# Four instead of six buffers of exponentials between ScalarE and the attention's value products

**Trace summary.** The page is one execution under the profiler, slowest core; times in us unless marked ns, Lnnn a source line. Parts: engine busy times, 40 slices in busy tenths (PEclk is TensorE's granted clock), DMA queues, the critical chain, the costliest instruction groups (busy, mean ns, idle before and its releaser), DMA issues. The chain is left out here.

```text
span 1494.4 us, 25326 instructions
## 1 busy us (share of the span) xinstructions
PE 1151.8 (77%) x7838; PEld 669.9 (45%) x7839; DVE 855.4 (57%) x3185; ACT 461.3 (31%) x813; POOL 757.2 (51%) x939
## 2 busy tenths in 40 slices
PE   0248899888889889879889879850598899999980
PEld 0114464553563653653653633510354555555540
DVE  8754385764775865766765754443444454455542
ACT  5102316216216216216126115210132333333330
POOL 1510066576577576576575574766133444444440
PEclk9957999999999999999999889985799999999995
DMA  9161543943943944944844734545999999777769
GB/s 336 54 120 35 115 164 124 279 155 104 289 146 113 288 139 117 282 154 106 263 141 109 246 123 162 179 140 186 388 358 354 247 285 215 129 136 134 136 95 341
DMA packets 137203, 279.85 MB, mean 187 GB/s; under 512 B 15118, under 2 KB 50646, under 8 KB 136603
## 3 DMA queue, kind: packets, MB, share of 16 engines
q1 hardware_dynamic: 73738, 120.97, 27.4%
q10 hardware_dynamic: 44304, 115.09, 22.8%
q0 software_dynamic: 19072, 42.68, 14.5%
HBM read 174.75 MB, written 117.32 MB: 195 GB/s over the span
## 5 line engine op out<-in xcount | busy, mean ns | idle before, releaser
L1711 PE MATMUL bank<-ring,xT 128*128 x1140 | 217.6, 328 | 17.5 <-issue 15.6
L1063 DVE CUSTOM_DVE_ANT_0 probs<-bank,mask_q 128x256 f16<-128x256 f32 x512 | 189.7, 419 | 57.1 <-issue 55.3
L469 POOL TENSOR_TENSOR w_out<-w_raw,w_out 128x512 f16<-128x512 f32 (+1 forms) x192 | 187.7, 1005 | 5.2
L1632 POOL DMA_INDIRECT acc_dram<-y,index x95 | 148.2, 1560 | 30.2 <-issue 21.3
L775 PE MATMUL bank<-k_stack,q_stack 65*128 65x256 f16 x512 | 112.6, 306 | 60.5 <-DVE row_max L1063 38.2
L1711 PEld LDWEIGHTS bank<-ring,xT 128*128 128x128 f16 x1140 | 107.3, 97 | 100.7 <-issue 58.3
L569 ACT ACTIVATE probs<-bank 128x1024 f32<-128x1024 f32 x128 | 127.8, 1024 | 79.1 <-PE bank L797 78.8
L1631 POOL TENSOR_TENSOR last_nothing<-ones 1x1 f16<-1x1 f16 x95 | 18.8, 198 | 213.3 <-ACT y L1663 119.4
L442 POOL TENSOR_TENSOR rstd<-var_eps,neg_half 128x1 f32<-128x1 f32 x48 | 26.6, 554 | 185.3 <-DVE var_eps L1095 185.3
L1742 PE MATMUL bank<-ring,hT 128*128 x475 | 118.0, 379 | 0.5 <-DVE hT L1875 0.5
L794 PE MATMUL bank<-mask_k,ident 128*128 128x512 f16 x256 | 99.9, 390 | 16.0 <-DMA q_stack<-m_dram 10.8
(11 more groups left out here) (239 smaller groups left out, 2176.4 us busy)
## 6 DMA issues: line engine op xcount, KB each, us to landing
w_dram<-w_out ACTq DMA_DIRECT2D x66, 640.0 KB, 3.6
ring<-w_dram SPq DMA_DIRECT2D x32, 1280.0 KB, 11.0
x_rows<-xs_dram ACTq DMA_DIRECT2D x95, 264.0 KB, 3.7
w_raw<-gu ACTq DMA_DIRECT2D x64, 384.0 KB, 5.0
xs_dram<-zeros_dram SPq DMA_DIRECT2D x8, 1056.0 KB, 16.0
q_stack<-q_dram SPq DMA_DIRECT2D x32, 256.0 KB, 8.1
w_raw<-da ACTq DMA_DIRECT2D x32, 256.0 KB, 5.3
w_raw<-db ACTq DMA_DIRECT2D x64, 128.0 KB
```

Source lines behind the costliest of these rows:

```text
L469: ins = pool.tensor_tensor(dst, src, high, ALU.subtract)
L1063: last = dve.tensor_tensor_reduce(out=biased_scores[:, 2 * (u % 2) + r], in0=bank[:, 6 + u % 2, r * SEQ:(r + 1) * SEQ], in1=mask_q[:, qt, ...
L1632: pool.indirect_dma_start(out=acc_dram[u % 2], out_offset=bass.IndirectOffsetOnAxis(ap=index[:, u], axis=0), in_=y32[:, u % XBUFS, :], in_ ...
L1711: last = pe.matmul(bank[:, 2 + u % 2, 0:GU], xT[:, u % XBUFS, lp, ft, :], columns(slot, ft // 2, rp, ft % 2 * GU, GU), start=(ft == 0 and ...
```

**Timings so far.**

- time, median of 3 runs: 1491.64 us (1488.3 to 1493.28)
- the profiled execution's own time: 1496.14 us
- its span: 1494.4 us
- mean granted TensorE clock: 0.917
- TensorE matmul busy: 1151.8 us (77%)
- VectorE busy: 855.4 us (57%)
- ScalarE busy: 461.3 us (31%)
- GpSimd busy: 757.2 us (51%)
- exponentials on ScalarE (L569): 128 of 1024 ns
- value products on TensorE (L831): 512 matmuls

**Reference program.**

```python
def _L0_xattn_ref(X, encoder_output, causal_mask, padding_mask, Wq, bq, Wk, bk, Wv, bv, Wo, bo):
    ...
    scores = jnp.einsum('bgrqd,bgkd->bgrqk', q, k) / jnp.sqrt(jnp.float32(HD))
    scores = jnp.where(causal_mask[None, None, None, :, :], -jnp.inf, scores)
    scores = jnp.where(padding_mask[:, None, None, None, :], -jnp.inf, scores)
    w = jax.nn.softmax(scores, axis=-1)
    out = jnp.einsum('bgrqk,bgkd->bgrqd', w, v)
    out = out.reshape(b, H, LQ, HD).transpose(0, 2, 1, 3).reshape(b, LQ, HID)
    return out @ Wo.T + bo
```

**Patch.**

`PROBS` is the number of buffers of `probs`, each 1024 elements of 4 bytes in each partition. It stands in the allocation, in the wait of the exponentials, and in the choice of the buffer on both engines.

```diff
-    PROBS = 6
+    PROBS = 4
```

**Estimate beforehand.** TensorE was taken as the bound where the change acts. Seven steps at 2.25 us give 15.8 us, plus some 2 to 3 us in the first row, together about 18 us: 1509.5 us, range 1502 to 1515 us.

**Outcome.** Run time went up by 1.8%.

With four buffers the kernel takes 1519.62 us (median of 4, 1512.72 to 1524.36) against 1492.46 us with six: a ratio of 1.0182, 95% interval 1.0152 to 1.0211. It is 27 us slower; the top of the forecast range was 1515 us. The span of the profiled execution went from 1494.4 to 1519.7 us, and its mean granted TensorE clock from 0.917 to 0.907.

What follows compares the result with a forecast made beforehand.

Steps and rivals of the forecast that it cites:

- the first row: The row with attention alone: pays some 2 to 3 us for the same two waits.
- Unit 4: ScalarE exponentials held until the first value product ends: start 1 us later, absorbed by work queued on TensorE.
- Unit 8: ScalarE exponentials held until the second value product ends: TensorE's next scores wait, about 1.05 us lost.
- Unit 12: ScalarE exponentials held by the third value product, router copies behind: 2.25 us later at the logits, first 1.05 us included.
- TensorE's clock: No term in the sum; counter-case: less busy TensorE keeps full clock longer, about 1493 us; within 0.3% had chance 0.07.

**Why the prediction was wrong.**

The prediction said 1509.5 us, from 1502 to 1515, and slower; the kernel took 1519.62 us. Its sum was 15.8 us of waits in the seven steps that have a router part and an attention part, and 2 to 3 us in the first row. The direction and the places were right, and a whole term was missing.

**Unit 4, whose exponential must now wait for the first value product, expected to be delayed and absorbed: right.** From the first to the second product TensorE takes 11.50 us a step with six and with four buffers.

**Unit 8, whose exponential must now wait for the second value product, expected to cost 1.05 us before the scores of unit 10: right in place, close in size.** The wait is 1.15 us, and 21.5 instead of 13.0 us pass in seven steps between the second product and unit 10. The prediction missed that 0.4 us a step comes back before the third product. With this wait alone put into the kernel with six buffers, it took 1501.82 against 1493.73 us.

**Unit 12, which must now wait for the third value product, and the router's two copies behind it, expected to bring the delay at the router's logits to 2.25 us in all: right in place, slightly too large.** From the second product to the logits a step takes 11.66 instead of 9.66 us, so 2.0 us. The seven steps lose 13.5 us in waits, where 15.8 were forecast. TensorE had finished the copies' input before the third product began at 483.04, yet they started at 485.95, right behind unit 12. The Trainium skill, in "TensorE: Matmul & The Clock Gate", in the table at its head, calls the queue of ScalarE a strict FIFO, and this trace agrees. With four buffers and the copies moved ahead of unit 12 the kernel took 1492.77 instead of 1519.62 us.

**The first row, expected to pay 2 to 3 us for the same two waits: too large, and offset elsewhere.** From its second to its third product it took 6.8 us instead of 5.1, so 1.7 us. But from the transpose of its row maxima to the output product it took 46.1 us with six and 46.0 us with four buffers, because the stretch up to the first product and the product itself were shorter, with fewer matmuls at half clock. Whether that hangs on the buffers was not tried.

**TensorE's clock, for which the sum had no term, and which the prediction named only as likelier to stay at full speed if TensorE was less busy: this is the step that failed.** Behind the longer wait before the logits (1.97 us instead of 0.79) the granted clock fell to 1.2 GHz in six of seven steps. Score matmuls of 512 columns then took 0.63 instead of 0.38 us, and in three of the six steps the slow stretch reached the fourth value product, which took 3.2 to 3.4 us instead of 1.92. That makes 12.5 us in seven steps between the logits and the attention's output product, nearly as much as the waits themselves. The fall comes from the wait: with four buffers and the wait filled by repeated score matmuls, the logits came exactly as late, 4.87 us behind the third product, the clock stayed at 2.4 GHz in all seven steps, and the kernel took 1513.16 us with more work in it. The Trainium skill names the same two levels, in "TensorE: Matmul & The Clock Gate", section "Wait — 56ns, not 53.3ns?", with starts 426.7 and 215.7 ns apart at 512 columns; this trace has 0.42 and 0.22 us.

The kernel before already shows such a fall, in its first row:

```profile
134.98 0.38 PE L794 MATMUL bank<-mask_k,ident 128*128 128x512 f16 x1 [1.93 <-DVE q L1050]
...
137.53 0.63 PE L797 MATMUL bank<-q_stack,k_stack 68*128 68x512 f16 x1
```

A wait of 1.93 us is followed within 3 us by matmuls at half clock. These rows could have priced the missing term.

So the main cause of the 27 us: with four buffers the exponential of unit 12 waits for the third value product and holds up the router's copies, which stand behind it in ScalarE's order. TensorE waits 1.2 us longer for the logits in each of seven steps and then, in six of them, runs its next matmuls at half clock. With that wait of unit 12 alone the kernel with six buffers took 1507.96 us, 14.2 more; with the wait of unit 8 alone 8.1 more; and with four buffers and only the copies moved ahead of unit 12 the loss was gone, at 1492.77 us. The same move gains 5 us with six buffers (1487.78 us), so a cost of four buffers, 4 us by the medians and 2.5 by the ratios, remains in that run. Its trace still has the wait at unit 10; the intervals of the two ratios overlap.

What stays open is how often the clock fell in the executions without a trace. It fell in six of seven steps in one execution with four buffers and in four of seven in one with unit 12 alone. The others have only a mean clock of the whole execution: 0.905 to 0.913 with four buffers, 0.915 to 0.919 with the wait filled, and 0.914 to 0.924 in the 38 of the kernel with six buffers. Open is also whether the wait at unit 10 makes the fall behind the logits more frequent, and so why the two waits alone add to 22 us and not to 27.

**What to carry to other kernels.**

The number of buffers matters through one question: which instruction now waits for which release, and what stands behind it in the same engine's order. Five buffers cost 0.2%, four cost 1.8%, and over half of that came through two copies that use no such buffer; before buying memory back, look whether work that others wait for can stand ahead of the instruction that waits. When a change adds a wait in front of TensorE, price the wait and then the matmuls right behind it at the lower clock as well, by a stretch of the same trace that shows both speeds.

**What the runs showed of the hardware that was not expected.**

A wait of 1.97 to 2.02 us before a group of small matmuls (24 of 32 columns in 0.77 us) was followed by half clock in ten of fourteen steps in two kernels, one traced execution of each. With the same matmuls behind a wait of 0.77 to 0.79 us it was in none of seven steps, in each of three kernels: the one before, the one with five buffers, and the one with six buffers in which only unit 8 waits longer. With the wait filled down to 0.22 us it was in none either. Eight more matmuls per step, 1.76 us of repeated scores, made the kernel with four buffers about 8 us faster.
